# A graph layer and a tree-routed FFN on one core: edges over two queues, a reordered hand-over between the stages, a packed router

## The chip, the cores and the metric

The kernel runs on one core of a Trainium2 chip. The metric is the device time of one execution in microseconds (us). Before: 957.49 us, the median of three runs (957.37 to 959.04).

## What is computed

The input is x, 625 nodes of 512 features, with 10,000 edges (src, dst). Two layers are added onto x, each behind a layer norm; everything is float32.

```python
x = x + gnn(layernorm(x), edges, W, b_w, a, b_a)
x = x + ffn(layernorm(x), rw, rb, w1, b1, w2, b2)

# gnn: h = nodes @ W + b_w
#   e = leaky_relu((h @ a[:D])[dst] + (h @ a[D:])[src] + b_a, 0.2);  w = exp(e)
#   out = segment_sum(w / segment_sum(w, dst)[dst] * h[src], dst)
# ffn: seven router rows give p = sigmoid(x @ rw.T + rb), a tree of depth 3 gives 8 leaf probabilities
#   out = sum over 8 experts of leaf[e] * (gelu(x @ w1[e] + b1[e]) @ w2[e] + b2[e]),  512 -> 2048 -> 512
```

## The kernel before

There are five blocks of 125 nodes (`TB`, `NB`). Nearly every float32 product is made of three products of a high and a low float32r part (`product`, L1075 to L1079): high times high, high times low, low times high. ScalarE writes the high part (a Copy into float32r), VectorE subtracts it and writes the low part. All engines are programmed by hand, each with its own list of instructions in a fixed order, and semaphores between them. There is no planner: the order of the calls in each engine's block is the order of the work.

**Edges to counts.** SyncE (SP) loads `edge_i` (src, then dst, L278 and L279), then x, the graph weight and the first FFN weights. VectorE turns the edges into keys (L741 to L752): `dst_lo`, `dst_val` and their negatives. Then 20 steps of four chunks (125 edges by 80 columns) build one-hot rows. `one_hot_step` on VectorE writes `oh_src` (L675) and most of `oh_dst` (L679); for the last `ACT_ROWS[i]` chunks of a step ScalarE writes `oh_dst` instead, in two instructions (`far`, L405 and L408). TensorE multiplies them into a count matrix, 20 products a step, four for each block column (`count_steps`, L1091). The steps form three groups of 7, 7 and 6; at the end of a group `take_counts` on ScalarE (L419) copies out each block as soon as its last product is done, and VectorE adds it (L695, L702). Between the steps TensorE does the transposes of the normalised x (`transpose_block`, L1085) and the products `hidden_graph`. Before all that it runs nine products of 512 columns on `iota_src` to bring up its clock (L1138); `iota_src` is written by GpSimd.

**Attention.** ScalarE makes `exponentials` (L439), VectorE multiplies by the counts (`weights`, L817), ScalarE makes the high part (`attention_hi`, L425), VectorE the low part (`weights_lo`, L821). TensorE aggregates (`attend`, L1176): output blocks 0 to 2 together over the five source blocks jb, then block 3, then block 4.

**Hand-over to the FFN.** VectorE divides by the denominators, adds to `acc`, and takes the statistics (`second_layernorm`, L852 to L859); GpSimd makes `rstd` and `shift`; ScalarE writes the normalised block (L373; VectorE the last one, L887); TensorE transposes it; ScalarE writes `xt_hi` (L380) and `xt_raw` (L390), VectorE `xt_lo` (L663). VectorE's order is: blocks 0 to 2 of the norm, `transposed_lo` of blocks 0 and 1, norm 3, `transposed_lo` 2, norm 4, `transposed_lo` 3, the last normalised block, `transposed_lo` 4.

**Router and first steps of the FFN.** `router(hf)` multiplies 128 columns of router weights, of which seven are real, with half of the nodes: 4 parts of three products a half, two halves. ScalarE takes exp(-(logit + rb)) from PSUM (L516), TensorE transposes it (`tree`, L1231), VectorE makes the leaf probabilities. The hidden units of an expert come in 8 pairs of tiles (`q`); the first two pairs of expert 0 are computed directly (`classic`, 12 products for a tile and a half of the nodes), all 62 others by a Strassen scheme of seven products (`step`). In all of them the second layer (`output`) of the pair before is put in between. PSUM has eight banks: `y_ps` 0 to 4 hold the output sums, `r_ps` 0 to 2 everything else. `classic` uses `r_ps[u % 3]`.

**What SP does at that point.** It waits for `agg_done`, `router_done` and `front_ready`, loads `w1` of pair 2 (L310 to L312), then waits for `s_lo_ready` (the low parts of the Strassen sums of the nodes), issues the broadcast of b2 (2,000 KB, L314) and only then the `w1` of pair 3 and the `w2` of pair 2.

The products on the order of which the prediction rests are these lines of TensorE's program:

```python
            classic(0, 0, (0,))
            transpose_block(NB + 3)
            pe.wait_ge(rt_ready, 1)
            router(0)
            pe.wait_ge(xt_raw_ready, 3)
            transpose_block(NB + 4)
            pe.wait_ge(xt_ready, NB + 5)
            pe.wait_ge(xt_raw_ready, NB)
            router(1)
            classic(0, 0, (1,))
            tree()
            classic(0, 1)
```

## Time and profile before

| | |
|---|---|
| median of 3 runs | 957.49 us (957.37 to 959.04) |
| the profiled execution | 958.65 us |
| its span, first to last instruction | 956.9 us |
| mean granted TensorE clock | 0.996 of full speed |
| TensorE products busy | 942.1 us, 98% of the span, 5318 products |
| VectorE busy | 701.8 us, 73% |
| ScalarE busy | 502.8 us, 53% |
| GpSimd busy | 7.1 us, 1% |
| DMA | 74.06 MB, mean 77 GB/s |

The profile is of one execution. PE is TensorE's products, PEld its weight loads, DVE VectorE, ACT ScalarE, POOL GpSimd. The span is 1.75 us shorter than the time of that execution; what lies around it is not touched by the kernel's order. Products overlap in the pipeline, so their durations are longer than the distance from one start to the next; the distance is what counts. The chain of waits follows the work that ended last back from the end, so it names at each time the instruction that set the pace. Granted clock 1.00 is full speed (2.4 GHz), 0.50 is the lower level (1.2 GHz).

### The profile page before, as it was taken

Reading aid. Unit: us, or ns where it says so; the run is one execution under the profiler, and the core shown is the slowest. Engines: PE = TensorE matmul, PEld = TensorE weight load, DVE = VectorE, ACT = ScalarE, POOL = GpSimd, SP = SyncE. Lnnn points to the kernel's source line nnn. Section 1 sums busy time; section 2 is a strip of 40 time slices with the busy share of each in tenths; the row PEclk is TensorE's granted clock in tenths of the full one; section 3 lists DMA queues with packets and bytes.
Section 4 is the critical chain, followed back from the end, with each engine's and each line's share of the span. In section 5 each row is a group of like instructions: output and inputs, shape, how many; then the busy total and the mean of one; then the engine's idle time right before and its main releaser. Section 6 shows DMA issues by size and latency. Waiting matters only on the chain.

```text
span 956.9 us, 15023 instructions
## 1 busy us (share of the span) xinstructions
PE 942.1 (98%) x5318; PEld 846.2 (88%) x5318; DVE 701.8 (73%) x1320; ACT 502.8 (53%) x842; POOL 7.1 (1%) x25
## 2 busy tenths in 40 slices
PE   9999799999999999999999999999999999999998
PEld 8899788888888888888888888888888888888886
DVE  8997657777676777777677867777777777786774
ACT  7774545545545545545545555545555545555542
POOL 1000100000000000000000000000000000000000
PEclk9999999999999999999999999999999999999999
DMA  6200073232222222223222222222222322223201
GB/s 167 58 1 1 23 158 105 88 89 67 76 79 88 88 88 67 74 79 88 88 88 67 75 77 88 88 88 66 77 76 88 88 88 69 75 76 88 88 23 54
DMA packets 54782, 74.06 MB, mean 77 GB/s; under 512 B 3212, under 2 KB 36108, under 8 KB 54629
## 3 DMA queue, kind: packets, MB, share of 16 engines
q1 hardware_dynamic: 54704, 73.65, 26.5%
q8 instruction: 15, 0.25, 0.1%
q14 instruction: 13, 0.11, 0.0%
q10 hardware_dynamic: 50, 0.05, 0.0%
HBM read 72.41 MB, written 1.28 MB: 77 GB/s over the span
## 4 chain that ended last, share of the span: by engine, by line
PE 92%; DVE 4%; DMA 2%; ACT 1%; issue 0%; SPq 0%; DVEq 0%
PE y_ps L1077 15%; PE y_ps L1078 15%; PE y_ps L1079 15%; PE r_ps L1077 14%; PE r_ps L1079 14%; PE r_ps L1078 14%; PE y_ps L1091 3%; DMA w_raw<-in_w 2%; PE y_ps L1176 1%; DVE oh_src L675 1%; PE r_ps L1176 1%; DVE oh_dst L679 1%; PE r_ps L1085 0%; DVE xt_lo L663 0%; DVE s_lo L926 0%
## 5 line engine op out<-in xcount | busy, mean ns | idle before, releaser
L1077 PE MATMUL y_ps<-w_hi,h_hi 128*125 128x512 f32 x640 | 252.0, 394 | 0.0
L1078 PE MATMUL y_ps<-w_lo,h_hi 128*125 128x512 f32 x640 | 251.8, 393 | 0.0
L1079 PE MATMUL y_ps<-w_hi,h_lo 128*125 128x512 f32 x640 | 251.4, 393 | 0.0
L932 DVE TENSOR_TENSOR h_lo<-g,h_hi 128x314 fp32r<-128x314 f32 (+1 forms) x192 | 114.0, 594 | 142.0 <-ACT h_hi L523 142.0
L1079 PEld LDWEIGHTS y_ps<-w_hi,h_lo 128*125 128x125 f32 x640 | 118.5, 185 | 29.9
L1077 PEld LDWEIGHTS y_ps<-w_hi,h_hi 128*125 128x125 f32 x640 | 118.8, 186 | 9.5
L1078 PEld LDWEIGHTS y_ps<-w_lo,h_hi 128*125 128x125 f32 x640 | 118.5, 185 | 9.3
L1077 PE MATMUL r_ps<-s_hi,wt_hi 128*128 128x314 f32 x372 | 114.5, 308 | 0.9 <-DVE u L1010 0.9
L1079 PE MATMUL r_ps<-s_hi,wt_lo 128*128 128x314 f32 x372 | 115.1, 309 | 0.0
L1078 PE MATMUL r_ps<-s_lo,wt_hi 128*128 128x314 f32 x372 | 114.0, 306 | 0.0
L619 ACT ACTIVATE g<-z,b_now 128x314 f32<-128x314 f32 x62 | 34.6, 558 | 146.0 <-DVE z L1032 146.0
L556 ACT ACTIVATE wt_hi<-t_raw 128x1024 fp32r<-128x1024 f32 x62 | 65.8, 1061 | 86.1 <-DVE t_raw L955 86.1
L523 ACT ACTIVATE h_hi<-g 128x314 fp32r<-128x314 f32 (+1 forms) x192 | 106.5, 555 | 6.9
L544 ACT ACTIVATE g<-z_b,b_now 128x628 f32<-128x628 f32 x62 | 51.0, 822 | 77.6 <-DVE z_b L1042 77.6
L1077 PE MATMUL r_ps<-xt_hi,wb_hi 128*128 128x314 f32 x280 | 87.0, 311 | 2.8 <-DVE xt_lo L663 2.8
L1079 PE MATMUL r_ps<-xt_hi,wb_lo 128*128 128x314 f32 x280 | 86.4, 309 | 0.0
L1078 PE MATMUL r_ps<-xt_lo,wb_hi 128*128 128x314 f32 x280 | 85.9, 307 | 0.0
L1077 PEld LDWEIGHTS r_ps<-s_hi,wt_hi 128*128 128x128 f32 x372 | 70.1, 189 | 10.1 <-DVE u L1010 1.4
L973 DVE TENSOR_TENSOR w_lo<-w_raw,w_hi 128x1024 fp32r<-128x1024 f32 x63 | 77.1, 1225 | 0.6
L1078 PEld LDWEIGHTS r_ps<-s_lo,wt_hi 128*128 128x128 f32 x372 | 70.4, 189 | 8.0
L968 DVE TENSOR_TENSOR wt_lo<-t_raw,wt_hi 128x1024 fp32r<-128x1024 f32 x62 | 75.5, 1218 | 0.0
L612 ACT ACTIVATE g<-r_ps,b_now 128x314 f32<-128x314 f32 x62 | 32.5, 524 | 73.7 <-PE r_ps L1079 73.7
(163 smaller groups left out, 1588.4 us busy)
## 6 DMA issues: line engine op xcount, KB each, us to landing
w_raw<-in_w SPq DMA_DIRECT2D x128, 512.0 KB, 3.6
b_all<-in_b SPq DMA_DIRECT2D x1, 1920.0 KB
acc<-in_x SPq DMA_DIRECT2D x1, 1200.0 KB
out_x<-acc SPq DMA_DIRECT2D x5, 240.0 KB
xt_raw<-in_w_gnn SPq DMA_DIRECT2D x1, 1024.0 KB, 11.7
xn<-in_a_vec SPq DMA_DIRECT2D x2, 240.0 KB
xn<-in_b_w SPq DMA_DIRECT2D x1, 240.0 KB
b_all<-in_b SPq DMA_DIRECT2D x1, 80.0 KB
```

The lines of the kernel that those rows point to most:

```text
L523: act.activation(h_hi[q % 2][:, tile, cols], g[:, tile, cols], ACT.Copy).then_inc(h_hi_ready, 1)
L544: act.activation(g[:, 1, :], z_b[:], ACT.Gelu, bias=b1_now[:, 2 * q + 1:2 * q + 2]).then_inc(gelu_done, 1)
L556: act.activation(wt_hi[s][:], t_raw[:], ACT.Copy).then_inc(w1_hi_ready, 1)
L612: act.activation(g[:, 0, 0:HW], r_ps[:, 0, 0:HW], ACT.Gelu, bias=b1_now[:, 2 * q:2 * q + 1]).then_inc(gelu_done, 1)
L619: act.activation(g[:, 0, HW:NT], z21[:], ACT.Gelu, bias=b1_now[:, 2 * q:2 * q + 1]).then_inc(gelu_done, 1)
L932: dve.tensor_tensor(h_lo[q % 2][:, tile, cols], g[:, tile, cols], h_hi[q % 2][:, tile, cols].bitcast(F32), ALU.subtract).then_inc(h_ready, 1)
L968: dve.tensor_tensor(wt_lo[s][:], t_raw[:], wt_hi[s][:].bitcast(F32), ALU.subtract).then_inc(w1_ready, 1)
L973: dve.tensor_tensor(w2_lo[s][:], w2_raw[:, s, :, :], w2_hi[s][:].bitcast(F32), ALU.subtract).then_inc(w2_ready, 1)
L1077: pe.matmul(out_ap, lhs[0], rhs[0], start=start, stop=False, skip_group_check=onto)
L1078: pe.matmul(out_ap, lhs[0], rhs[1], start=False, stop=False, skip_group_check=onto)
L1079: return pe.matmul(out_ap, lhs[1], rhs[0], start=False, stop=stop, skip_group_check=onto)
L1091: return pe.matmul(y_ps[0:TB, jb, 0:OW], oh_src[:, s, jb * TB:(jb + 1) * TB], oh_dst[:, s, :], start=start, stop=stop)
```

## The change

- `edge_i[:, 1, :]` (dst) is loaded from ScalarE's queue, src stays on SP's. 
- VectorE first fills a tile `idle` with ones; the nine warm-up products read it and wait for it instead of `iota_src`. ScalarE runs one Abs on one column of it, which brings its table load ahead of the keys.
- `dst_lo_neg` is gone (ScalarE takes `dst_lo` with scale -1); `dst_val_neg` is made after the first one-hot chunk.
- The last step has one row of ScalarE instead of two. The last two count steps are written so that block columns 0 and 1 end earlier: step 18 for blocks 2 to 4, steps 18 and 19 for blocks 0 and 1, step 19 for blocks 2 to 4. ScalarE puts exponentials(0) ahead of its last one-hot, and attention_hi(0) ahead of the last two `take_counts`.
- `transpose_block(NB + 2)` is moved behind the last `attend`. VectorE does norm 3 ahead of `transposed_lo` 1, and the last normalised block ahead of `transposed_lo` 3 (with a semaphore of its own, `xn_last_ready`).
- The router's high and low parts lie side by side in `rwt_both` (7 + 7 columns); two products a part instead of three. ScalarE copies the logits (`take_logits`), `tree` multiplies them by a matrix `select` that adds high, low and bias rows (built by GpSimd, three instructions, and one DMA row), ScalarE then takes the Exp of the 125-row result.
- `classic` takes the banks of `CLASSIC_OUT` (two of them in `y_ps`), waits for other events, and its order is interleaved with the last transposes, the router and the tree (`between`).
- SP issues `w1` of pair 3 and `w2` of pair 2 ahead of b2.

```diff
-ACT_ROWS = (1, 1, 2, 2, 2, 1, 1, 0, 0) + (1,) + (2,) * 10
+ACT_ROWS = (1, 1, 2, 2, 2, 1, 1, 0, 0) + (1,) + (2,) * 9 + (1,)
...
-            sp.dma_start(edge_i[:, 1, :], dst.rearrange("(p c) -> p c", c=EC)).then_inc(edges_in, 16)
...
+            sp.wait_ge(front_ready, FRONT_PIECES)
+            load_w1(0, 3)
+            load_w2(0, 2)
             sp.wait_ge(s_lo_ready, 4)
             for rows, n in zip(PARTS, (WIDE, TB - WIDE)):
                 sp.dma_start(b2_all[rows, :], b2.rearrange("e d -> (e d)").partition_broadcast(n)).then_inc(b2_in, 16)
-            sp.wait_ge(front_ready, FRONT_PIECES)
-            load_w1(0, 3)
-            load_w2(0, 2)
...
+            pool.memset(logits[:], 1.0).then_inc(select_ready, 1)
+            pool.memset(select[:], 0.0).then_inc(select_ready, 1)
+            pool.wait_ge(select_ready, 2)
+            pool.tensor_tensor(select[0:14, 0:7], ident[0:14, 0:7], ident[0:14, 7:14], ALU.add).then_inc(select_ready, 1)
...
+            act.dma_start(edge_i[:, 1, :], dst.rearrange("(p c) -> p c", c=EC)).then_inc(edges_in, 16)
+            act.wait_ge(idle_ready, 1)
+            act.activation(distance[:, 0, 0:1], idle[:, 0:1], ACT.Abs).then_inc(tables_ready, 1)
+            act.wait_ge(tables_ready, 1)
...
+            act.wait_ge(scores_ready, 1)
+            exponentials(0)
             far(19)
-            act.wait_ge(scores_ready, 1)
-            for jb in range(3):
-                exponentials(jb)
+            exponentials(1)
+            exponentials(2)
             take_counts(2, 0)
             exponentials(3)
             take_counts(2, 1)
             exponentials(4)
-            for jb in (2, 3, 4):
-                take_counts(2, jb)
-            for jb in range(NB):
+            take_counts(2, 2)
+            attention_hi(0)
+            take_counts(2, 3)
+            take_counts(2, 4)
+            for jb in range(1, NB):
                 attention_hi(jb)
...
-            transposed_hi(NB + 3, NB + 4)
+            transposed_hi(NB + 3)
+            act.wait_ge(select_ready, 3)
+            take_logits(0)
+            transposed_hi(NB + 4)
             transposed_raw(NB + 3, NB + 4)
+            take_logits(1)
+
+            act.wait_ge(tree_done, 1)
+            act.activation(e_neg[:], y_ps[0:TB, 2, 0:8 * NB].rearrange("p (b n) -> p b n", b=NB), ACT.Exp,
+                           scale=-1.0).then_inc(e_neg_ready, 1)
...
             second_layernorm(2)
             transposed_lo(NB, from_raw=True)
-            transposed_lo(NB + 1, from_raw=True)
             denominators(3, 4)
             second_layernorm(3)
+            transposed_lo(NB + 1, from_raw=True)
             transposed_lo(NB + 2)
             denominators(4, 5)
             second_layernorm(4)
-            transposed_lo(NB + 3)
             dve.wait_ge(rstd_ready, 1 + NB)
             dve.tensor_scalar(xn[:, NB - 1, :], acc[:, NB - 1, :], moments[:, NB - 1, 0:1], rstd[:, NB - 1:NB],
-                              ALU.subtract, ALU.mult).then_inc(xn_ready, 1)
+                              ALU.subtract, ALU.mult).then_inc(xn_last_ready, 1)
+            transposed_lo(NB + 3)
             transposed_lo(NB + 4)
...
+            for part, blocks in (((18,), (2, 3, 4)), ((18, 19), (0, 1)), ((19,), (2, 3, 4))):
+                pe.wait_ge(oh_ready, (part[-1] + 1) * STEP)
+                pe.wait_ge(oh_far_ready, sum(ACT_ROWS[:part[-1] + 1]))
...
-                    m = product(y_ps[:, hf, 0:nw], (rwt_hi[:, k, :], rwt_lo[:, k, :]),
-                                (xt_hi[:, k, cols], xt_lo[:, k, cols]), k == 0, k == DK - 1)
+                    pe.matmul(y_ps[:, hf, 0:nw], rwt_both[:, k, :], xt_hi[:, k, cols], start=k == 0, stop=False)
+                    m = pe.matmul(y_ps[:, hf, 0:nw], rwt_both[:, k, :], xt_lo[:, k, cols], start=False, stop=k == DK - 1)
...
-                    m = pe.transpose(y_ps[0:TB, 2, 8 * b:8 * b + 7], e_neg_t[:, b * TB:(b + 1) * TB], ident[0:7, 0:7])
+                    m = pe.matmul(y_ps[0:TB, 2, 8 * b:8 * b + 8], logits[:, b * TB:(b + 1) * TB], select[:],
+                                  start=True, stop=True)
...
+                if isinstance(e, int) and e == 0 and q == 0 and t == 0 and b >= 3:
+                    pe.wait_ge(gelu_done, (4, 3)[b - 3])
...
-            classic(0, 0, (0,))
-            transpose_block(NB + 3)
+            classic(0, 0, (0,), between=lambda: transpose_block(NB + 3))
             pe.wait_ge(rt_ready, 1)
             router(0)
-            pe.wait_ge(xt_raw_ready, 3)
             transpose_block(NB + 4)
+            classic(0, 1, (0,))
             pe.wait_ge(xt_ready, NB + 5)
-            pe.wait_ge(xt_raw_ready, NB)
             router(1)
-            classic(0, 0, (1,))
-            tree()
-            classic(0, 1)
+            classic(0, 0, (1,), between=tree)
+            classic(0, 1, (1,))
```

The banks that the last lines use are `CLASSIC_OUT = r_ps 0, 1, 2, y_ps 4, y_ps 3, r_ps 0, 1, 2`, by the number u = 4q + 2 tile + half.

## Rows read from the trace of the kernel before

**Rows 1.** Busy: PE, PEld, DVE, ACT, POOL; then granted clock, DMA share, GB/s.

```profile
143.50:956.90 813.40, 808.96 (x4455) 723.01 (x4455) 585.92 (x1002) 414.52 (x683) 0.00 (x0) 1.00 0.26 79
```

**Rows 2.** TensorE's waits in the first 190 us: us, times, longest.

```profile
PE r_ps L1077 <- DVE xt_lo L663: 2.8, 1, 2.8
PE y_ps L1077 <- DVE xt_lo L663: 2.1, 1, 2.1
PE y_ps L1176 <- ACT attn_hi L425: 1.9, 1, 1.9
PE r_ps L1138 <- POOL iota_src L342: 1.6, 1, 1.6
PE r_ps L1077 <- DVE u L1010: 0.9, 1, 0.9
```

**Rows 3.** Timeline of the start: start, duration, engine, line.

```profile
0.74 0.39 SPq L278 DMA_DIRECT2D edge_i<-in_src  x1
1.20 0.27 SPq L279 DMA_DIRECT2D edge_i<-in_dst  x1
...
3.42 0.24 DVE L741 CAST edge_f<-edge_i 125x160 f32<-125x160 int32 x1 [3.42 <-DMA edge_i<-in_dst]
...
4.44 0.19 DVE L752 TENSOR_SCALAR dst_val_neg<-dst_val 125x80 f32<-125x80 f32 x1
4.54 0.38 DVE L675 TENSOR_SCALAR oh_src<-iota_src,edge_f 125x626 f16<-125x626 f16 x1
...
4.71 1.28 ACT L405 ACT_TABLE_LOAD   x1 [4.71 <-DVE dst_val_neg L752]
```

**Rows 4.** The chain of waits where it passes from VectorE to TensorE.

```profile
26.11 0.60 DVE xt_lo L663
...
58.44 1.09 PE r_ps L1159 x10
```

**Rows 5.** VectorE's timeline from the last counts to the last attention weights.

```profile
77.13 0.49 DVE L695 SCALAR_TENSOR_TENSOR count<-packed,count 125x314 f32<-125x314 uint16 x1 [2.15 <-ACT packed L419]
...
87.42 0.81 DVE L817 SCALAR_TENSOR_TENSOR ex_lin<-ex_lin,count 125x626 f32<-125x626 f32 x1
```

**Rows 6.** The chain of waits from the counts to attention.

```profile
76.67 0.43 ACT packed L419
...
78.83 0.96 ACT packed L419 x3
79.80 0.62 ACT attn_hi L425
80.67 0.35 PE y_ps L1176
...
93.17 3.61 PE y_ps L1176 x30
```

**Rows 7.** Stretches between TensorE's stops; granted clock third from the end.

```profile
80.67:93.17 12.50, 12.50 (x92) 12.50 (x93) 9.65 (x19) 2.89 (x4) 0.00 (x0) 0.86 0.01 1
...
105.24:111.80 6.56, 6.35 (x32) 5.85 (x32) 3.21 (x9) 1.88 (x3) 0.73 (x2) 0.74 0.00 1
...
113.84:121.57 7.73, 7.73 (x53) 7.53 (x54) 6.83 (x18) 5.92 (x12) 0.00 (x0) 1.00 0.23 70
121.57:135.40 13.83, 13.83 (x80) 12.49 (x80) 9.73 (x22) 8.55 (x15) 0.00 (x0) 1.00 0.66 141
```

**Rows 8.** Timeline of the hand-over and of the first Gelu.

```profile
101.55 0.68 DVE L663 TENSOR_TENSOR xt_lo<-xt_raw,xt_hi 128x500 fp32r<-128x500 f32 x1 [2.32 <-ACT xt_raw L390]
...
116.49 1.28 ACT L568 ACT_TABLE_LOAD   x1
...
117.47 0.70 PE L1231 MATMUL y_ps<-ident,z_b 7*125 7x7 f32 x5
```

**Rows 9.** The chain of waits through the loads behind the b2 broadcast.

```profile
126.67 14.68 DMA w_raw<-in_w
141.37 0.69 DVE t_raw L941
```

More of the change, by code:

```diff
@@ L93, in gnn_ffn_kernel @@
         leaf = sb(ctx, "leaf", [TB, NB, E])
-        rb_col = sb(ctx, "rb_col", [7, 1])
-        rb_neg = sb(ctx, "rb_neg", [7, 1])
+        logits = sb(ctx, "logits", [15, N])
+        select = sb(ctx, "select", [15, 8])
+        e_neg = sb(ctx, "e_neg", [TB, NB, 8])
         one_plus = sb(ctx, "one_plus", [TB, NB, 7])
@@ L137, in gnn_ffn_kernel @@
             dst_val = sb(gnn, "dst_val", [TB, EC])
-            dst_lo_neg = sb(gnn, "dst_lo_neg", [TB, EC])
             dst_val_neg = sb(gnn, "dst_val_neg", [TB, EC])
@@ L143, in gnn_ffn_kernel @@
             packed = [sb(gnn, f"packed{i}", [TB, NB, OW], I32) for i in range(2)]
+            idle = packed[1][:, 0, 0:256].bitcast(F16)
             den_safe = sb(gnn, "den_safe", [TB, NB])
@@ L267, in gnn_ffn_kernel @@
         FRONT_LO = [wb_lo[s][:, 2 * t:2 * t + 2, :, :] for s in range(2) for t in range(2)] + [w2_lo[0][:, t, :] for t in range(2)]
+        TRANSPOSED = [r_ps[:, bank, :] for bank in (0, 1, 2, 0, 1, 1, 0, 2, 1)] + [y_ps[:, 3, :]]
+        CLASSIC_OUT = [r_ps[:, 0, :], r_ps[:, 1, :], r_ps[:, 2, :], y_ps[:, 4, :], y_ps[:, 3, :]] + [r_ps[:, b, :] for b in range(3)]
         AGG = ((y_ps[0:TB, 0, 0:DA], r_ps[0:TB, 1, 0:DB]), (y_ps[0:TB, 1, 0:DA], r_ps[0:TB, 0, 0:DB]),
@@ L489, in _, with take_logits @@
             exponentials(4)
-            for jb in (2, 3, 4):
-                take_counts(2, jb)
-            for jb in range(NB):
+            take_counts(2, 2)
[3 more added lines that the diff above has]
+            for jb in range(1, NB):
                 attention_hi(jb)
+            def take_logits(hf):
+                act.wait_ge(router_done, hf + 1)
+                n0, w = HALVES[hf][0], min(HALVES[hf][1], N - HALVES[hf][0])
+                act.activation(logits[0:14, n0:n0 + w], y_ps[0:14, hf, 0:w], ACT.Copy).then_inc(logits_ready, 1)
             def second_normalize(b):
@@ L680, in one_hot_step @@
                                       ALU.is_equal, ALU.mult).then_inc(oh_ready, 1)
+                    if i == 0 and c == 0:
+                        dve.tensor_scalar(dst_val_neg[:], dst_val[:], -1.0, None, ALU.mult).then_inc(slopes_ready, 1)
             def field(gr, jb, upper):
@@ L737, in positive_part @@
                                   ALU.max).then_inc(relu_ready, 1)
+            dve.memset(idle[:], 1.0).then_inc(idle_ready, 1)
             dve.wait_ge(edges_in, 32)
@@ L747, in _ @@
             landed()
-            dve.tensor_scalar(dst_val[:], upper[:], FIELD - 1.0, 1.0, ALU.mult, ALU.add).then_inc(dve_seq, 1)
-            landed()
+            dve.tensor_scalar(dst_val[:], upper[:], FIELD - 1.0, 1.0, ALU.mult, ALU.add).then_inc(keys_ready, 1)
+            dve.wait_ge(keys_ready, 1)
             dve.wait_ge(dve_seq, seq[0])
-            dve.tensor_scalar(dst_lo_neg[:], dst_lo[:], -1.0, None, ALU.mult)
-            dve.tensor_scalar(dst_val_neg[:], dst_val[:], -1.0, None, ALU.mult).then_inc(keys_ready, 1)
             dve.wait_ge(iota_ready, 1)
@@ L1082, in transpose_block @@
                 b = i % NB
-                pe.wait_ge(xn_ready, i + 1)
+                if i == 2 * NB - 1:
+                    pe.wait_ge(xn_last_ready, 1)
+                else:
+                    pe.wait_ge(xn_ready, i + 1)
                 for k in range(DK):
-                    m = pe.transpose(r_ps[:, TP_BANK[i], k * TB:(k + 1) * TB], xn[:, b, k * P:(k + 1) * P],
+                    m = pe.transpose(TRANSPOSED[i][:, k * TB:(k + 1) * TB], xn[:, b, k * P:(k + 1) * P],
                                      ident[0:TB, 0:TB])
@@ L1133, in hidden_graph @@
                 m.then_inc(hg_done, 1)
-            pe.wait_ge(iota_ready, 1)
+            pe.wait_ge(idle_ready, 1)
             for _ in range(WARM_UP):
-                pe.matmul(r_ps[0:TB, 1, :], iota_src[:, 0:TB], iota_src[:, 0:512], start=True, stop=True)
+                pe.matmul(r_ps[0:TB, 1, :], idle[:, 0:TB], idle[:], start=True, stop=True)
             pe.wait_ge(consts_ready, CONSTS)
@@ L1164, in _ @@
             count_steps(14, gr=2, first=True)
-            for i in range(15, 19):
+            for i in range(15, 18):
                 count_steps(i, gr=2)
-            count_steps(19, gr=2, last=True)
+            for part, blocks in (((18,), (2, 3, 4)), ((18, 19), (0, 1)), ((19,), (2, 3, 4))):
+                pe.wait_ge(oh_ready, (part[-1] + 1) * STEP)
+                pe.wait_ge(oh_far_ready, sum(ACT_ROWS[:part[-1] + 1]))
+                for jb in blocks:
+                    for i in part:
+                        for c in range(STEP):
+                            m = count_chunk(i, c, jb, stop=i == 19 and c == STEP - 1)
+                    if part[-1] == 19 and jb < NB - 1:
+                        m.then_inc(cnt_done, 1)
+            m.then_inc(oh_used, 2)
             def attend(ib, jb, parts):
@@ L1246, in classic @@
                         w = (wb_hi[q][:, 2 * tile + k // 2, k % 2, :], wb_lo[q][:, 2 * tile + k // 2, k % 2, :])
-                        m = product(r_ps[:, u % 3, 0:HW], w, (xt_hi[:, k, cols], xt_lo[:, k, cols]), k == 0, k == DK - 1)
+                        m = product(CLASSIC_OUT[u][:, 0:HW], w, (xt_hi[:, k, cols], xt_lo[:, k, cols]), k == 0, k == DK - 1)
+                        if k == 1 and between is not None:
+                            between()
                     m.then_inc(classic_done, 1)
```

86 lines of the change are left out of this document (42 added, 44 removed).

## The prediction

> **What bounds the kernel now.** I read the stretches first. From 143.5 us to the end TensorE is busy 808.96 of 813.4 us at clock 1.00 [rows 1]; those 62 Strassen steps (813.4 / 62 = 13.1 us each) are not touched by the change. So only what lies ahead of 143.5 us can move, and it moves the end one for one. Next, TensorE's waits there [rows 2]: 2.8, 2.1, 1.9, 1.6 and 0.9 us, each of them once. The first, 1.6, is the wait for `iota_src` at the start; it costs nothing by itself, since the start is paced by something else. For that I read the chain of waits: it runs over the dst load, the keys and VectorE's one-hots up to `xt_lo` at 26.11 and only then over TensorE [rows 3, 4]. Last, the granted clock of the stretches between the stops [rows 7]: 0.86 over 12.50 us behind the 1.9 us stop and 0.74 over 6.56 us behind the 2.8 us stop, 1.00 behind the 2.1 us stop. At a level of 0.50 in part of them these stretches cost 12.50 x 0.14 = 1.75 and 6.56 x 0.26 = 1.7 us more than at full clock. The two stops thus cost more than their own length.
>
> The sum is made against the profiled execution (958.65 us, span 956.9); it stands 1.16 us above the median of 957.49, and I subtract the same gain from the median.
>
> **1. The start, 0.56 us.** src is issued at 0.74 and dst at 1.20 [rows 3]. From ScalarE's queue dst can be issued beside src: 1.20 - 0.74 = 0.46. The keys lose `dst_lo_neg`; a small VectorE instruction takes 4.54 - 4.44 = 0.10 to the next one [rows 3], and `dst_val_neg` only moves behind the first chunk, where it is still on VectorE's path. Sum 0.56. Bounds for the load: 0.46, and 0 if both transfers then share their engines and land together as late as before; I take 0.46, as the issue is what the row shows. The Trainium skill (DMA: Bandwidth & Descriptors, "Issuing engines are not separate DMA queues") says that a second issuing engine saves only the sequencer's time of initiation, usually little beside the DMA; by it the term would be the 0.39 us of the src issue in place of 0.46. The `idle` fill, the small Abs and the table load of 1.28 us [rows 3] lie ahead of the edges' arrival at 3.42 [rows 3] and cost nothing. What the early table load gives is nothing either: ScalarE's first one-hots come sooner, but VectorE paces this part. The warm-up moves ahead with the fill and ends ahead of the first counts, as now. GpSimd's three new instructions sit in its long idle time.
>
> **2. Start of attention, 1.1 us.** Attention starts at 80.67 [rows 6], behind a stop of 1.9 us [rows 2], so the counts end at 78.8. In between stands ScalarE: copy of block 0 at 76.67, two exponentials, three more copies, then attention_hi(0) at 79.80 [rows 6]. With the new order of the last 28 products (12 behind block 1 as now, 20 instead of 16 behind block 0) block 0 is ready 4 products, 0.55 us, sooner, and two copies (0.96 / 3 = 0.3 us each) move behind attention_hi(0). I follow it: copy at 76.1, exponential, copy, exponential, copy, attention_hi(0) at 78.6, first product at 79.55. VectorE's weights(0), two adds and 0.7 us behind the copy, are ready at 78.3. Gain 80.67 - 79.55 = 1.1. ScalarE does one chunk less, so the exponential ahead of its last one costs nothing; VectorE does one `oh_dst` more, hidden in the 2.15 us of idle time ahead of 77.13 [rows 5]. If that cover were gone, 0.3 us.
>
> **3. The clock behind it, 1.5 us.** The stop shrinks from 1.9 to 0.75 us. I expect full clock then: 90 products at 3.61 / 30 = 0.12 us [rows 6] take 10.8 in place of 12.50 us. What is late next is VectorE: from 77.13 to 87.42 [rows 5] it makes weights without a gap, and at full clock TensorE catches up. Shifted by 0.55 the last weights are ready at 87.6, their high part at 88.4, and 18 products behind that end at 90.55, 0.2 later than TensorE alone. So 93.17 [rows 6] becomes 90.55: 2.6 us for terms 2 and 3 together.
>
> **4. Start of `classic`, 1.3 us.** VectorE is idle 2.32 us ahead of `transposed_lo` 1 at 101.55 [rows 8]. Norm 3 (2.4 us) fits into it. `transposed_lo` 2 then waits only for its transpose, which now stands behind the last `attend`, and ends at about 103.95 instead of 105.24. TensorE's stop is 1.5 instead of 2.8 us.
>
> **5. The clock behind that, 1.7 us**, if 1.5 us of stop leave it up.
>
> **6. The router, 1.2 us.** 24 products become 16. From one product to the next it takes 7.73 / 53 = 0.146 us [rows 7]; 8 x 0.146 = 1.2. The 14 columns instead of 7 change nothing, since the array is passed by 314 columns of nodes in either case.
>
> **7. The wait for the last block, 1.9 us.** 2.1 us now [rows 2]. The last block is normalised before `transposed_lo` 3 (0.7 sooner) and its transpose is covered by 12 products of `classic` (1.75 us); 0.2 us remains ahead of the transpose.
>
> **8. The tree, -0.5 us.** Five transposes take 0.70 us [rows 8]. Now they are float32 products; the nearest row is the five at L1159, which run as ten and take 1.09 us [rows 4]. I take 1.2 with the logits' copy behind it. Bounds: 0 and -0.8.
>
> **9. First Gelus, -0.4 us.** Exp, table load (1.28 us, at 116.49 [rows 8]) and Gelus hang on the tree; they come only 3.0 us sooner in this part, TensorE 6. As `classic` u = 4 now lies in `y_ps` 3, `output` 3 waits for its Gelu; I get 0.2 to 0.6 us of wait. Bounds 0 and -1.0.
>
> **10. `w1` of pair 3, 0.9 us.** It lands at 141.37 after 14.68 us behind b2 [rows 9] and TensorE waits 0.9 for `u` [rows 2]. Issued ahead of b2 it is there in time.
>
> Sum: 0.56 + 1.1 + 1.5 + 1.3 + 1.7 + 1.2 + 1.9 - 0.5 - 0.4 + 0.9 = 9.3 us. 958.65 - 9.3 = 949.4 for an execution like the profiled one, 957.49 - 9.3 = 948.2 for the median.
>
> **Rivals.**
> *The clock still falls once.* For it: it fell behind a stop of 1.9 us. Against it: it did not fall behind one of 2.1 [rows 2, 7], so length alone does not decide, and the two stops left are 0.75 and 1.5. The second is the likelier: term 5 is gone, but the waits of terms 7 and 9 (0.6) vanish in it: 948.2 + 1.1 = 949.3. Chance 0.3.
> *It falls both times:* 1.5 more, 950.8. Chance 0.1.
> *A new wait on ScalarE.* Terms 8 and 9 at their ends, and dst no sooner: 0.3 + 0.6 + 0.46 = 1.4 more, 949.6. For it: the logits' copy stands in ScalarE's queue between the transposes' copies, so a late router holds up `xt_hi` 4. Chance 0.12.
> *b2 ahead of pair 4 (the slower side).* b2 (with pair 3 behind it the 14.68 us of [rows 9]) is now issued at about 120, and `w1` of pair 4 comes behind it. VectorE needs it at the head of the step of pair 3, with `hidden_lo` and all sums queued behind. TensorE reaches the step of pair 2 at 135.40 now [rows 7], at 127 then, and the next one at 127 + 13.1 = 140. Even at 15.5 us for the whole queue it lands at 136. The kernel is slower than before only when it lands 9.3 us past 140, at 149.5, and each us beyond costs one: at 151 it would give 959.0. Chance 0.02.
> *The reordering does nothing,* because the wait moves to another event of the same chain: terms 2 to 5 fail, 5.6 back, 953.8. For it: several queues are tightly coupled. Against: each wait's releaser is on ScalarE or VectorE with idle time ahead of it. Chance 0.03.
> The forecast as it is: 0.43.
>
> **Range.** 946.6 (every bound on the good side: 0 for terms 8 and 9, 0.7 of latencies that I counted) to 951.3 (both clock falls and the lost start). The chances: a measurement of this kernel tells about 0.2% (1.9 us) from no change; faster 0.97, the same 0.01, slower 0.02.
>
> **What the profile would show.** First one-hot at 4.0 instead of 4.54, TensorE's first transpose stop 0.55 earlier (term 1). Attention's first product 1.7 us sooner on the clock of the trace, stop 0.7 (term 2). Granted clock 1.00 in attention and in `classic` (terms 3, 5). `xt_lo` before `classic` without VectorE idle ahead of it (term 4). 16 router products, ten tree products, no stop of 2 us between (terms 6 to 8). `output` 3 waiting for ScalarE (term 9). No DMA in the chain at 141 (term 10). The prediction is wrong if any clock stretch below 1.00 stays, or if the steps from pair 2 on take other than 813 us.

## The result and the profile after

The changed kernel takes 948.18 us (948.11 to 948.29, five runs), the kernel before beside it 958.07 us (957.37 to 959.04, five runs): ratio 0.9897, 95% interval 0.9887 to 0.9908. The forecast was 948.2 us, with a range of 946.6 to 951.3. The number came out partly by luck: terms 1 and 3 of the sum are too large, the cost of term 9 did not come, 1.2 us were won where nothing was forecast, and the forecast started from a time 1.16 us below the execution whose rows it added up.

The profiled execution of the changed kernel took 948.18 us, its span is 946.4 us and its mean granted clock 1.00. TensorE's waits in its first 190 us, to be read beside [rows 2]:

```profile
PE r_ps L1163 <- DVE packed L766: 1.5, 1, 1.5
PE r_ps L1099 <- DVE xt_lo L687: 1.4, 1, 1.4
PE y_ps L1210 <- ACT attn_hi L435: 0.7, 1, 0.7
PE y_ps L1116 <- DVE oh_src L699: 0.6, 1, 0.6
```

The 1.9 became 0.7, the 2.8 became 1.4, the 2.1 is gone, and so is the 0.9 for `u`. (L1163 are the warm-up products. They end ahead of the first counts in both kernels, and that wait costs nothing, as before.)

The timeline of the start, to be read beside [rows 3]:

```profile
0.74 0.56 ACTq L453 DMA_DIRECT2D edge_i<-in_dst  x1
0.75 0.38 SPq L283 DMA_DIRECT2D edge_i<-in_src  x1
...
1.33 1.28 ACT L455 ACT_TABLE_LOAD   x1 [1.33 <-PEq L1415]
...
3.63 0.24 DVE L768 CAST edge_f<-edge_i 125x160 f32<-125x160 int32 x1 [2.23 <-DMA edge_i<-in_src]
...
4.54 0.39 DVE L699 TENSOR_SCALAR oh_src<-iota_src,edge_f 125x626 f16<-125x626 f16 x1
```

dst is issued 0.46 us sooner, as forecast, and yet the conversion of the edges starts 0.21 us later than before (3.63 for 3.42): it now waits for src. One key operation is gone and one has moved behind the first one-hot chunk, which makes up for it, so the first one-hot row stands at 4.54 in both kernels. How much of the 0.21 us belongs to the kernel is taken up below the table.

The stretches of the front, in the columns of [rows 7]. The kernel before:

```profile
93.17:105.24 12.07, 8.87 (x74) 8.30 (x72) 9.23 (x31) 4.94 (x8) 3.09 (x7) 1.00 0.00 0
105.24:121.57 16.33, 14.07 (x85) 13.41 (x86) 11.44 (x29) 9.55 (x18) 0.73 (x2) 0.90 0.11 34
121.57:135.54 13.97, 13.97 (x81) 12.59 (x80) 9.73 (x22) 8.55 (x15) 0.00 (x0) 1.00 0.66 140
```

The changed kernel, the same sections by what is computed (attention blocks 0 to 2; blocks 3 and 4 and the norm; `classic`, router and tree up to u = 4; then up to the step of pair 2):

```profile
79.66:91.40 11.74, 11.63 (x92) 11.19 (x93) 10.24 (x20) 3.29 (x6) 0.00 (x0) 1.00 0.01 1
91.40:101.93 10.53, 8.71 (x73) 8.27 (x72) 9.27 (x31) 5.71 (x10) 3.68 (x8) 1.00 0.00 0
101.93:113.66 11.73, 11.73 (x83) 11.36 (x83) 9.28 (x18) 6.21 (x14) 0.54 (x1) 1.00 0.15 47
113.66:127.56 13.90, 13.90 (x81) 12.41 (x79) 13.07 (x33) 11.19 (x21) 0.00 (x0) 1.00 0.67 176
```

Section by section against before: 12.50 to 11.74 (-0.76), 12.07 to 10.53 (-1.54), 16.33 to 11.73 (-4.60), 13.97 to 13.90 (-0.07). Ahead of them the attention starts 1.01 us sooner (80.67 to 79.66). That makes 7.98 us at the step of pair 2. The span is 956.9 - 946.4 = 10.5 us shorter, so another 2.5 us lie behind it: some 1.3 in the first steps (the wait for `u`, and what hung on it) and 1.2 spread over all the others. VectorE's `u`, once a step, shows the latter; the fifth and the last of 62, before and after:

```profile
192.28 0.48 DVE L1010 TENSOR_TENSOR u<-p_sb,r_ps 128x314 f32<-128x314 f32 x1 [0.60 <-issue]
...
935.74 0.48 DVE L1010 TENSOR_TENSOR u<-p_sb,r_ps 128x314 f32<-128x314 f32 x1 [0.94 <-PE r_ps L1079]
```

```profile
183.04 0.48 DVE L1032 TENSOR_TENSOR u<-p_sb,r_ps 128x314 f32<-128x314 f32 x1 [0.61 <-issue]
...
925.37 0.48 DVE L1032 TENSOR_TENSOR u<-p_sb,r_ps 128x314 f32<-128x314 f32 x1 [0.95 <-PE r_ps L1101]
```

57 steps take 743.46 us before (13.043 each) and 742.33 us after (13.023 each), at clock 1.00 in both. A step has 72 products in both kernels, and the 0.02 us are no stop of their own: nowhere in the steps looked at (the ninth to the 58th) do two products start more than 0.24 us apart.

**How executions are compared below.** The time at which TensorE's first real stop ends (the transposes of the third block, "T3") differs by up to half a microsecond between executions that have the same front. So the table gives landmarks behind T3, in us: the first product of attention, the first of its block 3, the first of `classic`, and the first `u` of VectorE. "Falls" counts the stretches at clock 0.50 ahead of that `u`. "Edges" is the time at which VectorE starts to convert them. Each line is one profiled execution. In before, e1, e4 and e5 the first `u` waits for the `w1` load behind b2, and TensorE waits only for a part of that, so there the column overstates what the span loses.

| kernel | edges | T3 | attention | block 3 | classic | first u | falls |
|---|---|---|---|---|---|---|---|
| before | 3.42 | 26.75 | 53.92 | 66.26 | 78.49 | 116.29 | 2 |
| e1, before again | 3.30 | 26.65 | 53.91 | 64.91 | 77.13 | 116.96 | 2 |
| changed | 3.63 | 26.88 | 52.77 | 64.36 | 75.05 | 104.08 | 0 |
| e2, one queue | 3.37 | 26.77 | 52.76 | 64.35 | 75.01 | 104.10 | 0 |
| e3, late x | 3.36 | 28.15 | 52.77 | 64.35 | 75.05 | 104.13 | 0 |
| e4, b2 first | 3.41 | 26.64 | 52.75 | 64.33 | 75.01 | 111.59 | 0 |
| e5, before padded | 3.19 | 26.54 | 53.89 | 64.89 | 77.11 | 113.50 | 0 |
| e6, old counts | 3.17 | 26.85 | 53.88 | 66.28 | 76.95 | 105.98 | 1 |
| e7, old norm | 3.85 | 27.09 | 52.76 | 64.35 | 76.55 | 107.07 | 1 |
| e8, old tail | 3.12 | 26.57 | 52.72 | 64.30 | 74.96 | 105.68 | 0 |
| e9, negate on GpSimd | 3.31 | 26.98 | 52.77 | 64.34 | 75.04 | 104.08 | 0 |
| e10, high parts first | 3.53 | 26.66 | 52.76 | 63.98 | 74.66 | 103.72 | 0 |
| e11, before, w1 first | 3.29 | 26.63 | 53.92 | 64.93 | 77.15 | 110.82 | 1 |
| e12, old counts and norm | 3.31 | 26.57 | 53.88 | 64.86 | 77.09 | 107.56 | 1 |

The edges column says how far a single trace can be trusted at the start. Changed, e4, e6, e7, e8 and e12 issue the edges from two queues, with x right behind, by the same instructions; their conversion starts anywhere from 3.12 to 3.85. The kernels with one queue (before, e1, e2, e5, e9, e10, e11) lie between 3.19 and 3.53. A difference of 0.2 or 0.3 us between two single traces is within that spread.

### The profile page after: what moved, and what is told of

Read it like the earlier page. It is cut to its first block, busy times and chain, and to the rows that moved or that the text cites. A ratio compares the mean times of both kernels' runs of the same rounds, so it can differ in the third digit from the quotient of the medians.

```text
span 946.4 us, 15025 instructions
## 1 busy us (share of the span) xinstructions
PE 936.6 (99%) x5315; PEld 841.2 (89%) x5315; DVE 703.1 (74%) x1320; ACT 501.8 (53%) x842; POOL 8.4 (1%) x28
## 4 chain that ended last, share of the span: by engine, by line
PE 94%; DVE 4%; ACT 1%; issue 1%; DMA 0%; DVEq 0%
PE y_ps L1099 16%; PE y_ps L1100 16%; PE y_ps L1101 16%; PE r_ps L1099 14%; PE r_ps L1100 14%; PE r_ps L1101 14%; PE y_ps L1116 3%; DVE oh_src L699 1%; PE y_ps L1210 1%; DVE oh_dst L703 1%; PE r_ps L1110 0%; DVE stats L786 0%; DMA edge_i<-in_src 0%; DVE acc L1001 0%; DVE ex_lin L842 0%
## 5 line engine op out<-in xcount | busy, mean ns | idle before, releaser
L1099 PE MATMUL r_ps<-xt_hi,wb_hi 128*128 128x314 f32 x272 | 84.0, 309 | 1.4 <-DVE xt_lo L687 1.4
L1100 PE MATMUL r_ps<-xt_lo,wb_hi 128*128 128x314 f32 x272 | 83.7, 308 | 0.0
L1101 PE MATMUL r_ps<-xt_hi,wb_lo 128*128 128x314 f32 x272 | 83.5, 307 | 0.0
```

The lines of the kernel that those rows point to most:

```text
L1099: pe.matmul(out_ap, lhs[0], rhs[0], start=start, stop=False, skip_group_check=onto)
L1100: pe.matmul(out_ap, lhs[0], rhs[1], start=False, stop=False, skip_group_check=onto)
L1101: return pe.matmul(out_ap, lhs[1], rhs[0], start=False, stop=stop, skip_group_check=onto)
```

## The experiments

**e1: the kernel before once more,** to see whether the rate of the steps belongs to the kernel or to the chip.

> The kernel before, unchanged, once more, for its trace. In the two traces at hand a Strassen step takes 13.04 to 13.05 us before and 13.02 after, which adds 1.2 us over the steps, though the change touches none of them. Theory A: the rate of a step belongs to the chip or the execution, not to the kernel; then here, on the chip of the other runs of this job, a step takes what it takes in their traces, within 0.005 us. Theory B: it belongs to the kernel (other addresses or another phase of the loads against the products); then it takes 13.04 to 13.05 here and 13.02 in the changed ones.

Measured: 959.09 us (one run); 13.043 us a step again, on the chip on which e2 to e4 take 13.023. The rate belongs to the kernel. The trace also shows the clock falling at other places than in the first trace of this kernel: not behind the 1.9 us stop, but behind the 2.8 us one and, further on, behind the 2.1 us one:

```profile
103.78:110.30 6.52, 6.52 (x27) 6.48 (x28) 3.21 (x9) 1.88 (x3) 0.73 (x2) 0.53 0.01 1
112.00:120.00 8.00, 6.79 (x35) 6.61 (x36) 6.25 (x10) 4.54 (x9) 0.00 (x0) 0.79 0.22 67
```

**e2: one queue for the edges.** The changed kernel with

```diff
             sp.dma_start(edge_i[:, 0, :], ...)   # src
+            sp.dma_start(edge_i[:, 1, :], ...)   # dst
...
-            act.dma_start(edge_i[:, 1, :], ...)
```

> The changed kernel with both edge loads on SP's queue again, src first, as before; everything else as changed. Theory A (two queues are worse): the keys start at 3.4 us instead of 3.63, all of the front moves 0.2 us ahead, time 948.0, 0.2 below the changed kernel. Theory B (the queue makes no difference, the late landing in the trace was one execution's): keys at 3.6 here too and the same time. Theory C (the issue time was saved as forecast and something else held the cast): keys at 3.9 or later, 0.3 slower.

Measured: 948.08 us (947.89 to 948.11), ratio to before 0.9891 (0.9874 to 0.9907), no different from the changed kernel. In this trace the conversion starts at 3.37 instead of 3.63 and the first one-hot at 4.28 instead of 4.54, but T3 is only 0.11 sooner. Both values of the conversion lie within what the two-queue kernels show by themselves (3.12 to 3.85), so neither way of loading the edges is shown to be the faster one.

**e3: x held back** until both edge loads have landed (two queues kept).

```diff
             sp.dma_start(edge_i[:, 0, :], ...)
+            sp.wait_ge(edges_in, 32)
             sp.dma_start(acc[...], x)
```

> The changed kernel, two queues, but SP issues x and all loads behind it only when both edge loads have landed. Theory A (the packets of x, issued at 1.18 instead of 1.52 us, get in between those of the edges): the keys start near 3.0 us. Theory B (the two edge loads share their engines and land together): the keys start at 3.6 as in the changed kernel. In either case x comes some 2.5 us later; if VectorE then waits for it ahead of its statistics at 12.15, the later front says nothing on the edges.

Measured: 949.51 us (one run). The conversion starts at 3.36. That is neither the 3.0 of theory A nor the 3.6 of theory B, and e12 (3.31), e6 (3.17) and e8 (3.12) start as soon or sooner with x issued at 1.18 or 1.19, right behind the edges. So whether x's packets hold up the edges is not shown. What the run does show is the other side, VectorE waiting for x when x comes late:

```profile
13.33 1.29 DVE L787 BATCH_NORM_STATS2 stats<-acc 125x6 f32<-125x512 f32 x2 [1.46 <-DMA acc<-in_x]
```

It waits for x, 1.46 us, T3 is 1.27 us later, and the time is 1.3 us longer.

**e4: b2 ahead of w1 again** in the changed kernel.

```diff
-            sp.wait_ge(front_ready, FRONT_PIECES)
-            load_w1(0, 3)
-            load_w2(0, 2)
             sp.wait_ge(s_lo_ready, 4)
             ...                                  # b2
+            sp.wait_ge(front_ready, FRONT_PIECES)
+            load_w1(0, 3)
+            load_w2(0, 2)
```

> The changed kernel with b2 issued ahead of w1 of pair 3 and w2 of pair 2 again. Theory A (term 10 of the prediction): TensorE waits near 0.9 us for u in the step of pair 2 or a little more, as the loads are needed 8 us sooner but b2 also starts 6 us sooner; the time is 0.9 to 3 us above the changed kernel. Theory B (the w1 load is hidden now in either order, as b2 is issued at 120.8): no wait and the same time within 0.2 us.

Measured: 954.04 us (one run), 5.9 more than the changed kernel, with TensorE waiting 4.3 us for `u`. The chain of waits of this run:

```profile
119.78 0.73 DVE s_lo L948
120.53 0.34 SPq L318
...
121.26 15.28 DMA w_raw<-in_w
136.57 0.69 DVE t_raw L963
```

b2 can't be issued ahead of `s_lo`, and the load behind it lands 15.3 us later, at 136.6: 4.8 us sooner than before [rows 9], while TensorE has come 8 us nearer. The clock falls once at the end of that stop (138.6 on), so the 5.9 us are 4.3 us of waiting and, for the most part of the rest, that fall.

**e5: the kernel before with the three new tiles allocated and not used** (`logits`, `select`, `e_neg`), which moves the addresses of all tiles behind them.

> The kernel before with the three new tiles of the change (logits, select, e_neg) allocated and never used, so that all tiles behind them lie at other addresses; no instruction differs. The run of the kernel before gave 13.043 us a Strassen step on the chip on which the changed kernels gave 13.023, so the rate belongs to the kernel. Theory A (addresses): a step takes 13.023 here, and the time is 1.1 to 1.2 us below that of the kernel before. Theory B (something else in the program, as the place of its instructions or the phase of the loads): a step stays at 13.043 and the time is the same.

Measured: 958.15 us (956.2 to 959.43, ten runs), ratio 1.0001 (0.9991 to 1.001). A step takes 13.053 us: addresses move the rate by 0.01, but away from that of the changed kernel. The other use of this run is its clock. The stretches behind the 1.9 us and the 2.8 us stop:

```profile
80.43:91.60 11.17, 11.17 (x92) 11.07 (x93) 9.67 (x19) 2.89 (x4) 0.00 (x0) 1.00 0.01 1
103.65:110.21 6.56, 4.80 (x32) 4.34 (x32) 4.10 (x11) 3.12 (x6) 0.73 (x2) 1.00 0.01 1
```

All three stops are there at their old lengths (2.8, 2.1 and 1.9 us), and in this execution the clock never falls ahead of the steps. One caution on the rate: the changed kernel also lacks two small tiles of the old one (`rb_col`, `rb_neg`), so e5 has other addresses than before, but not those of the changed kernel.

**e6: the old order of the counts and of attention_hi** in the changed kernel.

```diff
-            for i in range(15, 18):
-                count_steps(i, gr=2)
-            for part, blocks in (((18,), (2, 3, 4)), ((18, 19), (0, 1)), ((19,), (2, 3, 4))):
-                ...
+            for i in range(15, 19):
+                count_steps(i, gr=2)
+            count_steps(19, gr=2, last=True)
```

(and on ScalarE the last three `take_counts` ahead of all `attention_hi`).

> The changed kernel with the last two count steps and the copies in front of attention_hi(0) in the old order (terms 2 and 3 undone). Theory A (the clock falls behind a stop of this length): the stop is 1.8 us again, the granted clock behind it falls below 1.00, and the section up to block 3 takes 12.5 us instead of 11.7; the time is 1.1 + 0.8 = 1.9 us above the changed kernel. Theory B (the clock fell for another reason): only the 1.1 us of the stop, granted clock 1.00 all along.

Measured: 949.48 us (948.7 to 950.23), ratio 0.9905 (0.9888 to 0.9921): 1.3 more than the changed kernel. The four runs lie in two pairs: 948.70 and 948.85 at mean clock 1.000, 950.10 and 950.23 at 0.998. By these clocks one fall costs 1.4 us, the lost order itself 0.6.

**e7: the old order of the norm** (`transposed_lo` 1 ahead of norm 3, the transpose of block NB + 2 inside the last `attend`).

```diff
+            transposed_lo(NB + 1, from_raw=True)
             denominators(3, 4)
             second_layernorm(3)
-            transposed_lo(NB + 1, from_raw=True)
```

> The changed kernel with norm 3 behind the first two transposed_lo and the transpose of block 2 inside the last attend again (term 4 undone). Theory A: classic starts 1.3 us later behind a stop of 2.8 us, the clock falls behind it and costs 1.0 to 1.7 us more; the time is 2.3 to 3.0 us above the changed kernel. Theory B (no clock fall): 1.3 us. Theory C (the last block's chain sets the pace in classic anyway): under 0.5 us.

Measured: 951.43 us (one run), 3.2 more than the changed kernel. The stop of 2.8 us is back, `classic` starts 1.50 us later behind T3, and the clock falls right behind it (0.74 over 103.64 to 110.20). From there to `u` another 1.5 us are lost.

**e8: the old tail of the front** (`classic` without `between`, the tree behind the second half).

```diff
-            classic(0, 0, (0,), between=lambda: transpose_block(NB + 3))
+            classic(0, 0, (0,))
+            transpose_block(NB + 3)
             ...
-            classic(0, 1, (0,))
             ...
-            classic(0, 0, (1,), between=tree)
-            classic(0, 1, (1,))
+            classic(0, 0, (1,))
+            tree()
+            classic(0, 1)
```

> The changed kernel with classic, the last transposes, the router and the tree in the old order on TensorE (term 7 undone); the router of two products stays. Theory A: a stop of near 1.9 us for the last block's xt_lo is back, and small stops ahead of the tree; the time is 1.9 to 2.5 us above the changed kernel. Theory B (the norm's new order alone brings the last block in time): a stop under 1 us.

(ScalarE's Gelu of the second half waits for the event that fits this order.) Measured: 949.45 us (one run), 1.3 more. The stop is 1.4 us at the router, not 2.1; most likely the new order of the norm covers the rest, but no run takes the two apart.

**e9: one queue, and `dst_val_neg` on GpSimd.**

```diff
+            pool.wait_ge(keys_ready, 1)
+            pool.tensor_scalar(dst_val_neg[:], dst_val[:], -1.0, None, ALU.mult).then_inc(slopes_ready, 1)
...
-                    if i == 0 and c == 0:
-                        dve.tensor_scalar(dst_val_neg[:], dst_val[:], -1.0, ...)
```

> The changed kernel with both edge loads on SP's queue again, and dst_val_neg computed by GpSimd beside VectorE instead of by VectorE behind the first chunk. Theory A (the start is on the path up to the first transpose stop, but VectorE's lead is used up by the wait for x): first one-hot 0.26 us sooner than in the changed kernel, the 0.11 us of dst_val_neg gone from VectorE's row of chunks, yet at most 0.1 to 0.2 us of it arrives at the step of pair 2; time 947.9 to 948.1, no difference from the 948.08 of the one-queue kernel that the runs can tell. Theory B (every 0.1 us of VectorE ahead of the counts counts): 0.4 us sooner at the first transpose stop and 947.8. Rival: GpSimd's instruction is slow and ScalarE's first far one-hot waits for it: first ScalarE one-hot behind 5.5 us, and a stop of TensorE for a far one-hot, 948.3 or more.

Measured: 948.01 us (947.83 to 948.32), ratio 0.9893 (0.9876 to 0.9909). VectorE's timeline when it comes to x:

```profile
4.21 0.39 DVE L701 TENSOR_SCALAR oh_src<-iota_src,edge_f 125x626 f16<-125x626 f16 x1
...
12.15 1.29 DVE L786 BATCH_NORM_STATS2 stats<-acc 125x6 f32<-125x512 f32 x2 [0.45 <-DMA acc<-in_x]
```

The first one-hot comes 0.33 us sooner and 0.11 us of work is gone, and then VectorE stands 0.45 us for x; T3 is at 26.98. In this execution the whole gain ends there. x is a bound in some executions only: e6 (0.22 us), e2 (0.06) and this one wait for it and start the statistics at 11.94 to 12.15, while e8 and e12 start theirs at 11.71 and 11.76 without a wait.

**e10: high parts first in attention's last source block.** As e9, and

```diff
-            for ib in range(3):
-                attend(ib, NB - 1, (0,))
-                if ib == 0:
-                    pe.wait_ge(attn_lo_ready, NB)
-                m = attend(ib, NB - 1, (1,))
-                m.then_inc(agg_done, 1)
+            attend(0, NB - 1, (0,))
+            attend(1, NB - 1, (0,))
+            pe.wait_ge(attn_lo_ready, NB)
+            attend(0, NB - 1, (1,)).then_inc(agg_done, 1)
+            attend(1, NB - 1, (1,)).then_inc(agg_done, 1)
+            attend(2, NB - 1, (0, 1)).then_inc(agg_done, 1)
```

> As e9, and in attention's last source block TensorE does the products of attn_hi of the first two output blocks (8 products, about 1 us) before it waits for attn_lo; in the changed kernel it does 4 of them. Theory A (VectorE's weights pace the end of this part, as the stop of TensorE between 88.6 and 89.5 us shows): the stop of about 0.7 us for attn_lo shrinks to 0.2, the part from the first attention product to block 3 takes 11.2 to 11.3 instead of 11.74 us, the step of pair 2 comes 0.3 to 0.5 us sooner than in e9: 947.5. Theory B (what is won there is waited for at the next event, the denominators of the first output block and the norm behind them, since agg_done 1 now comes later): block 3 starts sooner, but classic and the step of pair 2 start where they did in e9, and the time is that of e9.

Measured: 947.57 us (947.53 to 947.65), ratio 0.9889 (0.9872 to 0.9905), 0.44 less than e9 beside it. Its stretch of attention:

```profile
79.43:90.79 11.36, 11.36 (x92) 11.13 (x93) 9.77 (x19) 3.30 (x6) 0.00 (x0) 1.00 0.01 1
```

Block 3 comes 0.38 us sooner than in the changed kernel, `classic` 0.39, `u` 0.36 (all behind T3): nothing is given back. This is the fastest version; its four runs lie below all of the changed kernel's (948.11 and up, timed on another occasion), though the two intervals against before overlap.

**e11: the kernel before with w1 of pair 3 and w2 of pair 2 ahead of b2,** the one edit of term 10 in the old kernel.

> The kernel before with one edit: SP issues w1 of pair 3 and w2 of pair 2 ahead of the b2 broadcast. This measures term 10 by itself in the old kernel, without the shorter front that made the same edit worth 5.9 us when it was undone in the changed kernel. Theory A (term 10 is the 0.9 us wait for u and what hangs on it): no DMA in the chain at 141, 0.9 to 1.3 us faster than before, 956.8 to 957.2 beside a kernel before at 958.1. Theory B (in the old kernel b2 just fits, and w1 of pair 3 hides some other wait behind it, such as the b2 rows or w1 of pair 4): less than 0.5 us. What the clock does in single executions moves this by up to 1.7 us either way, so the median of several runs counts.

Measured: 956.9 us (955.85 to 958.85, ten runs) beside 958.91 (13 runs), ratio 0.9989 (0.9977 to 1.0). No wait for `u` is left. Both kernels spread over 3 to 4 us with the clock, so runs at the same mean clock are compared: at 0.996 e11 takes 957.26, 957.43 and 957.47, the kernel before beside it 959.12, 958.41 and 958.28, so 1.2 us by the means and 1.0 by the middle values. A step still takes 13.043 us: the rate has nothing to do with SP's order.

**e12: both old orders, of counts and of norm,** in the changed kernel (the edits of e6 and e7 together).

> The changed kernel with both reorderings undone: the counts and attention_hi (as in e6) and the norm and the transpose of block NB + 2 (as in e7). Terms 2 to 5 of the forecast together, 5.6 us. Theory A (the two stops are independent and each is worth what it was worth alone: e6 +1.3, e7 +3.2): +4.5 us, 952.7, stops of 1.9 and 2.8 us back, one or two stretches at half clock in most executions (mean clock 0.995 to 0.998). Theory B (the clock fall is what couples them; both stops together make it fall more often): +5.6 us or more, 953.8 and up, with a spread between executions of 2 us or more. Theory C (undoing the first delays VectorE less than TensorE, so that the second stop gets shorter): less than 4 us, 952.0, and the second stop at 2.5 us or below.

Measured: 951.79 us (951.37 to 952.71), ratio 0.9936 (0.9919 to 0.9953): 3.6 more than the changed kernel, less than e6 and e7 together (4.5). None of the three theories is right as it stood. Theory C has the size, but not its reason, for the second stop is 2.8 us. What is missing is a fall: the clock kept its level behind the first stop and fell only behind the second. Against e7, which has the same single fall, this run is only 0.5 us later at `classic` and at `u`, the price of the old counts without a fall.

```profile
80.46:91.60 11.14, 11.14 (x92) 11.06 (x93) 9.63 (x19) 2.87 (x4) 0.00 (x0) 1.00 0.01 1
103.66:110.20 6.54, 6.54 (x36) 6.50 (x37) 3.60 (x10) 3.19 (x6) 0.73 (x2) 0.74 0.00 1
```

The first line is the measure of term 2 without the clock: with the old order and at full clock block 3 stands 64.86 behind T3, in the changed kernel 64.36.

## Why the prediction was right, and where it was not

| terms | forecast | profiled executions |
|---|---|---|
| 1 start | +0.56 | -0.13 |
| 2 start of attention | +1.1 | +1.14 |
| 3 clock behind it | +1.5 | +0.76 |
| 4 start of classic | +1.3 | +1.54 |
| 5 to 8 clock, router, last block, tree | +4.3 | +4.60 |
| 9 first Gelus | -0.4 | +0.07 |
| 10 w1 of pair 3 | +0.9 | about +1.3 |
| rate of the steps | 0 | +1.2 |
| sum | 9.3 | 10.5 |

10.5 is what these two executions show; the median of before lies 0.58 us below its profiled execution (958.07 to 958.65), so 9.9 us is the difference of the medians.

**Term 1 failed** in its larger part, the load. "From ScalarE's queue dst can be issued beside src" held, but the 0.46 us of the issue did not show at the landing: the conversion starts between 3.12 and 3.85 in the six kernels with two queues and between 3.19 and 3.42 in the four with the old front. The forecast took the issue "as the issue is what the row shows"; its lower bound, 0, is what the runs support. By the Trainium skill (DMA: Bandwidth & Descriptors, "Issuing engines are not separate DMA queues") the term would have been 0.39 us, the saved issue; neither that nor the 0.46 was seen at the landing. Why the early issue brings nothing stays open: e3 was to show x's packets in the way and does not. The smaller part, 0.10 us for the keys, held: from the start of the conversion to T3 it is 23.33 to 23.35 us in before, e1, e5 and e11, and 23.23 to 23.26 in changed, e4, e7 and e12 (in e6 and e8 the conversion itself took 0.13 and 0.17 us longer). The -0.13 of the table is the difference of two single traces; over all of them T3 is at 26.64 on average with the old front (before, e1, e5, e11) and at 26.77 with two queues (changed, e4, e6, e7, e8, e12). The chain also has a second feeder that the forecast left out, x: where it comes late, as in e9 (0.45 us) and e6 (0.22 us), an early start is lost in the wait for it.

**Term 2** was right in each step: first product 1.15 us sooner behind T3, stop of 0.7 us. The cause is shown by e6 and e12, which undo it (53.88).

**Term 3** is too large for two reasons. The clock did stay up. But in the kernel before a fall there costs 1.4 us, not 1.75 (block 3 at 66.26 against 64.89 to 64.93 in e1, e5 and e11, which have the same order and no fall there). And part of term 2 is given back: e12 to the changed kernel is 1.11 us at the first product and 0.50 at block 3. The forecast had named what is late next, VectorE's weights, with 0.2 us. It placed "their high part at 88.4, and 18 products behind that", and left out the low part, without which no more than four products can go on. The chain of waits of the changed kernel:

```profile
86.99 0.81 DVE ex_lin L842
87.83 0.74 ACT attn_hi L435
88.58 0.82 DVE attn_lo L846
89.45 0.38 PE y_ps L1210
...
91.40 3.60 PE y_ps L1210 x30
```

14 products remain behind 89.4, and block 3 comes 0.85 us later than the forecast 90.55 (0.13 of it because T3 was later). e10 shows the cause: four more high products in that gap bring back 0.38 us.

**Term 4** held; e7 takes it back (1.50 us at `classic`).

**Term 5** held where the clock falls: e7 and e12 need 30.5 us from `classic` to `u` and the changed kernel 29.0, so 1.5 for the forecast 1.7.

**Terms 6 to 8** were forecast with 2.6 us. Between e11 and e12, both with the old counts and norm and one fall, lie 33.67 and 30.47 us from `classic` to `u`, so 3.2 us, with term 9 in it (forecast for all four: 2.2). Undoing the interleaving alone costs 1.3 us in e8; how the rest divides between the router, the norm's order and the tree is not measured. The router's 16 products are 0.144 us apart, and the tree's ten products take 1.25 us, both as forecast:

```profile
109.77 1.25 PE L1266 MATMUL y_ps<-select,logits 15*125 15x8 f32 x10
```

**Term 9**: no wait for a Gelu, but only just. The table load came 5.1 us sooner (116.49 to 111.38), and 1.8 of that were won ahead of block 3 (93.17 to 91.40). Counted from block 3 it moved 3.3 us, for the forecast 3.0, and TensorE's u = 4 moved 6.1 (121.57 to 113.66, less 1.8), for the forecast 6. The step that failed is the wait at the end: the Gelu that frees `y_ps` 3 ends at 119.07, and the first product of `output` 3 starts at 119.22. The forecast had 0.2 to 0.6 us of wait; it is a margin of 0.15.

```profile
111.05 0.20 ACT L540 ACTIVATE e_neg<-y_ps 125x40 f32<-125x40 f32 x1 [1.62 <-PE y_ps L1266]
...
111.38 1.28 ACT L592 ACT_TABLE_LOAD   x1
...
118.56 0.51 ACT L592 ACTIVATE g<-y_ps,b_now 128x314 f32<-128x314 f32 x1
...
119.22 0.40 PE L1099 MATMUL y_ps<-w_hi,h_hi 128*125 128x512 f32 x1
```

**Term 10** held in size for the old kernel (e11, 1.0 to 1.2 us). As a part of this change it is worth far more: without it the shorter front would have brought 4.0 us instead of 9.9 (e4). The forecast priced the edit by the wait that it removes today; the load behind b2 came 4.8 us sooner, TensorE's demand 8 us.

**The rate of the steps** was the unforecast part, and it breaks the forecast's own condition that the steps take 813 us. It belongs to the kernel (e1), not to SP's order (e11), nor to the order of counts, norm or tail (e6 to e8 and e12 all take 13.023). Addresses of tiles alone move it by 0.01 (e5), in the other direction. But the changed kernel's own addresses were never tried with the old program, so addresses remain a candidate; that the nine variants of the changed kernel, with other instructions ahead of the steps, all keep 13.023 speaks for it. What makes it stays open.

**Rivals.** No fall shows in the five executions of the changed kernel (mean clock 0.999 or 1.00, times within 0.2 us), so "falls once" and "both times" did not occur. A new wait on ScalarE did not show: TensorE is busy for all of the 11.73 us from `classic` to u = 4. b2 ahead of pair 4 (the slower side) did not show: there is no wait for `u`. "The reordering does nothing" came true in part, for term 2: 0.6 of its 1.1 us turned up again as a wait further down the same chain. Terms 4 and 7 kept theirs.

So the gain of 9.3 us was forecast with 0.7 too much in term 1, 0.7 too much in term 3, some 1.4 too little in terms 2 and 4 to 10, and 1.2 of unknown origin left out: 10.5 between the two profiled executions. The forecast took its 9.3 off the median of 957.49, 1.16 us below the profiled execution. The two errors cancel, and that is luck: the mechanism of terms 2, 4, 5 and 10 is shown, the agreement to 0.1 us is not owed to it.

## What to carry to other kernels

A transfer that is issued sooner has not landed sooner. Read the landing, and read it in several executions: here it spreads over 0.7 us among kernels with the same loads, more than the 0.46 us that the early issue was to bring. Price the order of loads on a queue against the time at which the consumer will come after the change: 0.9 us of wait today was 4.3 us, and 5.9 us of time, once the front had become shorter. When a wait on a high part shrinks, look for the low part behind it, and let the engine do what needs the high parts alone first.

## What the runs showed of the hardware

**The length of a stop does not decide whether the clock falls behind it.** Before, e1, e5 and e11 have the same stops (1.9, 2.8 and 2.1 us, in this order). In the first the clock fell to 0.50 behind the 1.9 and the 2.8, in e1 behind the 2.8 (twice as long as elsewhere) and the 2.1, in e11 behind the 2.8 only, in e5 nowhere (in e1, e11 and e12 the fall behind the 2.8 begins in the last tenths of the stop). The first stop in e6 and e12 is 1.9 us in both, with a fall behind it in the one and not in the other. So one trace without a fall behind a stop, as the forecast had for the 2.1 us stop, says little on the next. What decides it is not shown here. A fall costs 1.4 us here (the pairs of e6). The kernel before spreads over 4 us (955.46 to 959.65 over all its runs), the longer times at the lower mean clocks, and the changed one, whose longest stop behind the warm-up is 1.4 us, over 0.2. Part of the gain is thus in the median, not in the best case: at mean clock 0.999 the kernel before once took 955.46 us, 7.3 more than the changed kernel.

**The rate of a TensorE-bound step depends on something other than its instructions**: 13.023, 13.043 and 13.053 us in kernels whose steps are written the same: 13.043 in before, e1 and e11, 13.053 in e5, 13.023 in the changed kernel and the nine variants built on it.
